# Attention: the sum of the dots over twelve heads, from VectorE to TensorE

**Profiler page.** How to read it: one execution, slowest core, us unless ns; L and a number is a source line. 1 busy time by engine, 2 the same in 40 slices (tenths; PEclk the granted TensorE clock), 3 DMA queues, 4 the chain that set the end, 5 groups by cost and what they waited for, 6 DMA issues and landing times. The chain is left out here.

```text
span 198.5 us, 4942 instructions
## 1 busy us (share of the span) xinstructions
PE 174.7 (88%) x1777; PEld 133.6 (67%) x1777; DVE 135.2 (68%) x550; ACT 80.6 (41%) x144; POOL 63.1 (32%) x69
## 2 busy tenths in 40 slices
PE   0059999998999889988899988999999999999990
PEld 0027658885999767877888877997873455665670
DVE  3869917548748999999999868583236747676320
ACT  0068735012655635645535371472461333332220
POOL 3029000411001276656664212007100154232351
PEclk9999999999999999999999999999999999999999
DMA  6999940002999300000004920003564544556111
GB/s 197 342 386 408 407 173 0 2 3 64 434 453 451 152 2 3 3 0 5 5 0 119 431 88 0 3 0 101 153 150 136 169 114 139 128 119 121 43 40 40
DMA packets 11022, 27.70 MB, mean 140 GB/s; under 512 B 4060, under 2 KB 7144, under 8 KB 10488
## 3 DMA queue, kind: packets, MB, share of 16 engines
q1 hardware_dynamic: 8728, 22.24, 30.2%
q10 hardware_dynamic: 1280, 3.15, 6.0%
q0 software_dynamic: 992, 2.02, 4.1%
HBM read 24.48 MB, written 2.91 MB: 138 GB/s over the span
## 5 line engine op out<-in xcount | busy, mean ns | idle before, releaser
L749 PE MATMUL ps<-region_experts,work 128*64 x96 | 17.1, 330 | 0.3 <-ACT work L1375 0.3
L751 PE MATMUL ps<-second_down_w,work 128*64 128x192 f32 x96 | 17.1, 330 | 0.0
L1363 ACT ACTIVATE work<-work 128x768 f32<-128x768 f32 x8 | 6.8, 844 | 24.1 <-DVE work L1173 24.1
L965 DVE MATCH_REPLACE8 work<-work 128x36 f32<-128x36 f32 x96 | 15.9, 177 | 0.0
L489 PE MATMUL ps<-region_tokenizer 128*128 128x192 f32 (+3 forms) x80 | 15.3, 341 | 0.0
L1457 POOL TENSOR_TENSOR pblk<-work 64x432 f32<-64x432 f32 x14 | 13.0, 926 | 6.3 <-DVE work L978 2.9
L749 PEld LDWEIGHTS ps<-region_experts,work 128*64 128x64 f32 x96 | 12.6, 137 | 3.5 <-issue 2.0
L533 PE MATMUL ps<-cst,pblk 128*72 128x128 f32 x96 | 12.0, 275 | 2.9 <-POOL pblk L1457 2.8
L520 PE MATMUL ps<-hnT_high,wq_high 128*128 128x288 f32 x48 | 14.0, 304 | 0.4 <-DVE hnT_high L896 0.4
L1439 POOL TENSOR_TENSOR work<-work 128x432 f32<-128x432 f32 x7 | 7.8, 1113 | 20.8 <-DVE work L965 20.8
L1504 POOL DMA_INDIRECT out_dram<-work,row_i x8 | 7.9, 990 | 19.6 <-DVE work L1183 19.6
(11 more groups left out here) (184 smaller groups left out, 463.4 us busy)
## 6 DMA issues: line engine op xcount, KB each, us to landing
region_experts<-w_dram SPq DMA_DIRECT2D x1, 4608.0 KB, 19.9
region_experts<-w_dram SPq DMA_DIRECT2D x1, 3072.0 KB, 10.8
region_experts<-b_dram ACTq DMA_DIRECT2D x16, 192.0 KB, 3.7
region_tokenizer<-pk_dram SPq DMA_DIRECT2D x5, 576.0 KB, 8.8
wq_s<-wqkv_dram SPq DMA_DIRECT2D x1, 2304.0 KB, 13.3
region_tokenizer<-xk_dram SPq DMA_DIRECT2D x3, 576.0 KB, 5.1
region_experts<-w1d_dram SPq DMA_DIRECT2D x1, 1536.0 KB, 8.0
xg_scratch<-work SPq DMA_DIRECT2D x2, 388.0 KB
```

Source lines behind the costliest of these rows:

```text
L749: nc.tensor.matmul(ps[0:GS, 5 + par, 0:D], hT[par][:, m, 0:GS], w2s[:, bass.ds(e, 1), m, :], start=(m == 0), stop=(m == FM - 1))
L751: mm = nc.tensor.matmul(ps[GS:P, 5 + par, 0:D], hT[par][:, m, GS:P], wb2[par][:, m, :], start=(m == 0), stop=(m == FM - 1))
L965: ins = nc.vector.match_replace(out=rr[par][:, g, :], in_to_replace=mx[:, g, :], in_values=dd[:, g, :], imm_value=BIG)
```

**Timings so far.**

| what | value |
|---|---|
| median of 3 executions | 200.84 us (200.07 to 200.96) |
| the profiled execution | 200.36 us, span 198.5 us |
| PE busy over the span | 174.7 us (88%) |
| DVE busy over the span | 135.2 us (68%) |
| POOL / ACT busy over the span | 63.1 / 80.6 us |
| 88 to 94 us (attention): PE, DVE, POOL, ACT busy | 5.46, 5.76, 3.72, 2.90 of 6.00 us |
| 106 to 112 us (end of attention): PE, DVE busy | 5.93, 5.44 of 6.00 us |

**Computes.**

```python
dots = jnp.einsum('bhid,bhjd->bhij', q, k) * scale[None, :, None, None]
se = dots.mean(axis=1, keepdims=True)
dots = jnp.where(diag, neg_inf, dots)
top_k = int(n * 0.75)
_, idx = jax.lax.top_k(dots, top_k)
...
dots = jnp.where(keep, dots, neg_inf) + se
attn = jax.nn.softmax(dots, axis=-1)
out = jnp.einsum('bhij,bhjd->bhid', attn, v)
```

**Patch.** TensorE forms the sum over heads itself: for each image of a pair, six matmuls over all 128 partitions (two heads at a time) accumulate in PSUM, next to the dots in bank 4. `se` becomes two buffers. VectorE reads the sum from PSUM in `head_mean`, ahead of the selection, and no longer sums `dd`. The next pair's dots wait for `se_done` as well, and VectorE's wait for `top8` stands in `row_max`. In the loop, two filler matmuls stand where three stood.

```diff
-        sraw = take2(N, "p (h n) -> p h n", h=1)
-        se = take2(N, "p (h n) -> p h n", h=1)
+        se = [take2(N, "p (h n) -> p h n", h=1) for _ in range(2)]
...
             def dots(s):
                 wait(pe, d_ev, s)
+                wait(pe, se_done, s)
                 (24 matmuls of the dots, as before)
+                for b in range(2):
+                    c0 = s * PT + b * N
+                    for m in range(HP):
+                        mm = nc.tensor.matmul(ps[64 * b:64 * b + N, 4, HP * N:(HP + 1) * N],
+                                              qT[:, m, c0:c0 + N], kT[:, m, c0:c0 + N],
+                                              start=(m == 0), stop=(m == HP - 1))
                 mm.then_inc(s_mm, 1)
...
                 if s >= 4:
-                    keep_busy(3, 7)
+                    keep_busy(2, 7)
...
             pe.wait_ge(d_ev, PAIRS)
+            pe.wait_ge(se_done, PAIRS)
...
-            nc.vector.memset(ps[:, 4:6, 0:HP * N], 0.0).then_inc(s_cleared, 1)
+            nc.vector.memset(ps[:, 4:6, 0:(HP + 1) * N], 0.0).then_inc(s_cleared, 1)
...
+            def head_mean(s, par):
+                dve.wait_ge(d_ev, s + 1)
+                wait(dve, logit, s - 1)
+                nc.vector.scalar_tensor_tensor(out=se[par][:, 0, ::-1], in0=ps[:, 4, HP * N:(HP + 1) * N],
+                                               scalar=-1.0 / HEADS, in1=const("diag_out")[:, ::-1], op0=ALU.mult,
+                                               op1=ALU.add).then_inc(se_done, 1)
             def select(s):
-                dve.wait_ge(d_ev, s + 1)
-                nc.vector.tensor_reduce(sraw[:, 0, :], dd.rearrange("p h n -> p n h"), axis=AX.X,
-                                        op=ALU.add).then_inc(se_sum, 1)
                 for g in range(HEADS):
                     ins = nc.vector.max(out=mx[:, g, :], in_=dd[:, g, :])
                 ins.then_inc(top8, 1)
             def drop(s, par):
-                dve.wait_ge(se_sum, s + 1)
-                dve.wait_ge(top8, s + 1)
-                nc.vector.scalar_tensor_tensor(out=se[:, 0, :], in0=sraw[:, 0, :], scalar=-1.0 / HEADS,
-                                               in1=const("diag_out"), op0=ALU.mult, op1=ALU.add)\
-                    .then_inc(se_done, 1)
                 for g in range(HEADS):
                     ins = nc.vector.match_replace(...)
                 ins.then_inc(dropped, 1)
             def row_max(s, par):
+                dve.wait_ge(top8, min(PAIRS, s + 2) if isinstance(s, int) else s + 2)
                 dve.wait_ge(logit, s + 1)
...
             def pair(s, par):
                 negated_dots(s)
                 row_sums(s - 2, par)
+                head_mean(s, par)
                 select(s)
                 row_max(s - 1, 1 - par)
                 drop(s, par)
...
             (GpSimd, and VectorE for the last pair)
-                in0=se.broadcast_to([P, HEADS, N])
+                in0=se[par].broadcast_to([P, HEADS, N])
```

More of the change, by code:

```diff
@@ L319, in build @@
             "qk_ev", "v_ev", "dots_ev", "pT_ev", "oT_ev"))
-        top8, dropped, se_sum, se_done, logit, rmax, shifted, expd, summed, invd, probs = (sem(n) for n in (
-            "top8", "dropped", "se_sum", "se_done", "logits_ready", "row_max", "shifted", "exp_done",
+        top8, dropped, se_done, logit, rmax, shifted, expd, summed, invd, probs = (sem(n) for n in (
+            "top8", "dropped", "se_done", "logits_ready", "row_max", "shifted", "exp_done",
             "row_sum", "row_inv", "probs_ready"))
@@ L987, in _ @@
             negated_dots(0)
+            head_mean(0, 0)
             select(0)
+            dve.wait_ge(top8, 1)
             drop(0, 0)
             negated_dots(1)
+            head_mean(1, 1)
             select(1)
@@ L1014, in _ @@
             dve.wait_ge(se_done, PAIRS)
-            nc.vector.tensor_tensor(out=rr[1], in0=se.broadcast_to([P, HEADS, N]), in1=rr[1],
+            nc.vector.tensor_tensor(out=rr[1], in0=se[1].broadcast_to([P, HEADS, N]), in1=rr[1],
                                     op=ALU.subtract).then_inc(logit, 1)
@@ L1438, in logits @@
                 pool.wait_ge(se_done, s + 1)
-                nc.gpsimd.tensor_tensor(out=rr[par], in0=se.broadcast_to([P, HEADS, N]), in1=rr[par],
+                nc.gpsimd.tensor_tensor(out=rr[par], in0=se[par].broadcast_to([P, HEADS, N]), in1=rr[par],
                                         op=ALU.subtract).then_inc(logit, 1)
```

**Predicted.** TensorE was to become attention's limit at about 6.1 us per pair. About 2 us late into the loop, less 0.05 us in each of four pairs and 0.3 us, left 1 to 1.5 us of loss: 201.8 us, range 199.5 to 203.6.

**After the run.** New time over old: 1.0108, so slower.

The changed kernel takes 202.98 us (median of 15; 201.41 to 203.84) against 200.36 us for the kernel before on the same chip: 1.0108 of its time, 95% interval 1.0078 to 1.0138. The ratios in this document are taken over the fast executions of both kernels and are not the quotients of the medians (here 1.0131). The profiled execution took 203.02 us, its span is 201.2 us, 2.7 us more than before (198.5 us).

The account below looks back on a forecast made before the run.

Parts of the forecast that it names:

- TensorE is close behind, and the limit moves to it: Attention loop: VectorE falls from 6.13 to about 5.4 us per pair, TensorE rises to about 6.1 and becomes the limit.
- Three fillers were put at 0.78 us: Attention loop: three filler matmuls take 0.78 us from issue to drain; one, 0.26 us, is dropped in four pairs.
- TensorE's 5.46 us: Attention: TensorE's time per pair before the change when it doesn't wait, expected to rise to about 6.1 us.
- Twelve matmuls, estimated at 0.9 us, between 0.58 and 1.16: Attention, per pair on TensorE: new matmuls cost 0.58 us if column halves overlap, up to 1.16 if not; estimate 0.9.
- TensorE enters the loop about 2 us late: Before the loop: four sets of new matmuls, 3.6 us, meet waits of 0.51 and 0.77 us and some 0.3 drain.
- The forecast 0.05 us per pair that come back: Attention loop: four pairs each give back 0.05 us of the delay built up before the loop.
- the gap ahead of the late transposes: End of attention, on the chain that ended last: 0.3 us may come back from this gap.
- 1 to 1.5 us of loss: Attention in total: what is left of the 2 us delay after the loop and the late gap give time back.
- The strongest way to the other side: Attention: column halves overlap, twelve matmuls cost at most 0.58 us, idle time swallows them; about 199.0 us; faster: chance 0.22.

**Why the prediction was right, and where it fell short.**

The prediction was 201.8 us, range 199.5 to 203.6, with slower as the likeliest outcome (0.48). The measured 202.98 us lies in the range, and the way was right; but the loss foreseen was about 1 us over the 200.84 us known then, and it is 2.6 us by the medians (1.6 to 2.8 us by the interval of the ratio). The steps in attention came out nearly as forecast. The other half of the loss, the clock behind attention, stood in no term of the sum, so it is in part luck that the time still lies in the range.

**The main cause.** TensorE took on more work in attention than it had idle time, and the delay put the stages behind attention where the granted clock falls to half. The first costs 1.40 us at the fourth output projection, the second 1.3 us behind it, in the up projection of the common expert, together the 2.7 us by which the span grew in the two profiled executions. The matmuls added to the kernel before, with VectorE's own sum kept, gave 204.10 us; VectorE's saving without the matmuls gave 197.07 us. So the change has a gain of 3.1 us on VectorE (200.13 - 197.07), and the delay on TensorE with the fall of the clock behind it consumes it whole.

**"TensorE is close behind, and the limit moves to it": right.** VectorE paced the kernel before with 6.13 us per pair, TensorE waiting 0.52 us of them. After the change TensorE has no wait left in the loop and VectorE waits. When the two fillers per pair were taken out, the time between the transposes went from 6.03 to 5.49 us, all of the filler's 0.54 us, as it does when TensorE is the limit. Two readings behind this step were off, without harm. Three fillers were put at 0.78 us, where the trace of the kernel before has 0.94 (from 95.66 us on); in the changed kernel two take 0.54 us, 0.27 each against the forecast 0.26. And TensorE's 5.46 us is its busy time in a stretch of 6.00 us, while a pair took 6.12 us with 0.52 of waiting, so 5.60; with VectorE's saving alone the transposes came every 5.48 us.

**"Twelve matmuls, estimated at 0.9 us, between 0.58 and 1.16": right, 0.85 us.** The reason given was that the code finishes one column half before the other. With the loops swapped, so that the halves alternate, the same matmuls took 0.55 us, and the kernel 199.88 us.

**"TensorE enters the loop about 2 us late": right,** 2.00 us at the first transposes of the probabilities (72.72 to 74.72 us), 2.20 us counted from the first dots. The forecast 0.05 us per pair that come back are about 0.1 us in fact (6.03 us against 6.12), and 0.24 us, not 0.3, came from the gap ahead of the late transposes. The sum of these, "1 to 1.5 us of loss", is 1.40 us in the trace. The two executions of the changed kernel at full clock took 201.41 and 201.46 us, about 1.1 us above the median of the kernel before, and 0.4 to 0.8 us above the five of its executions that show a mean clock of 1.000 (200.64 to 200.98); so the split into 1.40 and 1.3 us holds for the two profiles and not for each execution.

**The term that was missing: the clock.** The sum carried the delay through the later stages unchanged, as if they took the same time whenever they start. They don't. In the changed kernel the granted clock falls to half from 129 to 132.5 us and costs 1.3 us. Neither the new matmuls nor the waits behind attention did it directly: the kernel before with nothing but six fillers that delay the later stages (attention is 1.30 us longer in its profile) shows the same fall (0.51 from 129 to 132 us) and took 202.57 us, while the changed kernel without its loop fillers, with the same new matmuls, kept the full clock and took 199.39 us. With the last waits of attention filled, the fall came all the same (203.02 us). What orders the profiles of the eight kernels is when the last router matmuls, just ahead of the up projection, start: up to 125.02 us the clock stays full, from 125.80 us on it falls. Of the other executions only the mean clock over the span is known. In the 15 of the changed kernel it was 0.990 to 0.992 in eight, 0.996 or 0.997 in five and 1.000 in two, so the fall doesn't come every time; the kernel before, in 28 executions, never showed less than 0.995, and in its profile the clock falls only at the end, behind the last matmul.

The Trainium skill says in "TensorE: Matmul & The Clock Gate", Part 1, that a monitor sets the clock to one of two levels by how busy TensorE has been, looking at windows that run on their own and don't begin with the kernel. The two levels agree with the 0.50 and 1.00 here. Windows of that kind may be why a shift in time is enough, and why two executions kept the full clock, but no run here shows the windows themselves. Why the limit lies between 125.02 and 125.80 us stays open.

**The strongest way to the other side,** halves that overlap and give VectorE's saving at 199.0 us: the changed kernel doesn't overlap them. Where the swapped loops do, the kernel comes to 199.88 us, 0.9983 of the kernel before (0.9962 to 1.0004), and not to 199.0. The idle time ahead of the loop did not swallow the new matmuls: with alternate halves the first transposes still come 1.50 us later after the first dots than before (16.53 us against 15.03), which takes back most of the 1.80 us gained from there to the fourth output projection (43.03 us against 44.83). In the loop TensorE, at 5.73 us per pair, is still the limit.

**What to carry to other kernels.**

Work taken off the pacing engine is worth no more than the lead it has over the next one, here about 0.6 us per pair (6.12 us before, 5.48 us with VectorE's saving alone); price what is added to the second engine at the length it takes in its own order of issue (0.85 or 0.55 us for the same twelve matmuls, by the order of two loops). Filler that stood in idle time becomes cost as soon as the idle time is gone, and has to be weighed anew after every such move. And a late stage is not just shifted: look at the granted clock of the stages behind the change before calling the rest of a loss unexplained.

**What the runs showed of the hardware that was not expected.**

- The granted clock fell from 1.00 to 0.50 for 3.3 us while TensorE was busy in every half microsecond around; what it did before were the router's matmuls of nine columns. A filler of six matmuls that lengthened attention by 1.30 us was enough to bring it about in the kernel before, and filling the earlier waits (0.37, 0.25 and 0.51 us) did not prevent it.
- Matmuls of 128 rows, 36 weight columns and 36 moving columns took 71 ns each (0.85 us for twelve) with six in a row in one column half, and 46 ns each (0.55 us) when the halves alternated.
